# Channel mixing of a recurrent layer: rectifier and square on one engine, and the place of six weight casts

### What is the reference?

```python
h  = _ln(x, ln2_g, ln2_b)
h1 = _time_shift(h)
xk = h * cm_mix_k + h1 * (1.0 - cm_mix_k)
xr = h * cm_mix_r + h1 * (1.0 - cm_mix_r)
kc = jnp.square(jax.nn.relu(xk @ cm_Wk))     # 1024 -> 4096
rc = jax.nn.sigmoid(xr @ cm_Wr)
x  = x + rc * (kc @ cm_Wv)                   # 4096 -> 1024
...
out = x_in + s * silu(experts(xn))           # s is the x above
```

### Which lines change?

ScalarE rectifies in the PSUM bank itself, waits for that, and squares from the bank into `kc`; the bank is freed by the square. The `rel` tiles, the semaphore `kc_ok` and VectorE's `squares` go. TensorE's second product waits for the bank's `free` semaphore instead of `kc_ok`. The waits that guard `kc` against its readers move to ScalarE. VectorE does the statistics and rows of the next chunk in one block, at the head of a chunk. On GpSimd's queue the cast of a chunk is issued once the chunk's first `cwk` bank is full, ahead of its eight scatters.

```diff
-    rel = [at(f"rel{i}", [P, 2, C2], F32, (124 + 2 * i) * KB + 4128) for i in range(2)]
...
             for q2 in range(8):
-                for j in range(8):
-                    bk, nth = fill["cwk", q2, 2 * j]
-                    e.wait_ge(full[bk], nth + 1)
-                    t, k = 4 * q2 + j // 2, j % 2
-                    e.indirect_dma_start(slots, bass.IndirectOffsetOnAxis(ap=dest[:, t, k:k + 1], axis=0),
-                                         tokid[:, t:t + 1], None).then_inc(scat_st, 16)
+                bk, nth = fill["cwk", q2, 0]
+                e.wait_ge(full[bk], nth + 1)
                 if q2 > 0 and n_moe < len(moe):
                     bw, w, ei = moe[n_moe]
                     e.dma_start(bw[P * ei:P * (ei + 1), :],
                                 w[P * ei:P * (ei + 1), :]).then_inc(cast_moe, 16)
                     n_moe += 1
+                for j in range(8):
+                    bk, nth = fill["cwk", q2, 2 * j]
+                    e.wait_ge(full[bk], nth + 1)
+                    t, k = 4 * q2 + j // 2, j % 2
+                    e.indirect_dma_start(slots, bass.IndirectOffsetOnAxis(ap=dest[:, t, k:k + 1], axis=0),
+                                         tokid[:, t:t + 1], None).then_inc(scat_st, 16)
...
                         if g == 0 and kk % 2 == 0:
-                            e.wait_ge(kc_ok, 16 * q + kk // 2 + 1)
+                            bk2, nth2 = fill["cwk", q, kk // 2]
+                            e.wait_ge(free[bk2], nth2 + 1)
...
                 for j in range(16):
-                    f = 16 * q + j
                     bk, nth = fill["cwk", q, j]
                     e.wait_ge(full[bk], nth + 1)
-                    if f >= 2:
-                        e.wait_ge(kc_ok, f - 1)
-                    e.activation(flat(rel[f % 2][:]), ps[bk][:], AF.Relu).then_inc(free[bk], 1)
+                    if j == 0:
+                        if q == 0:
+                            e.wait_ge(x1_st[1], 48)
+                        else:
+                            bk2, nth2 = fill["cwv", q - 1, 3]
+                            e.wait_ge(full[bk2], nth2 + 1)
+                    e.activation(ps[bk][:], ps[bk][:], AF.Relu).then_inc(a_seq, n.up())
+                    e.wait_ge(a_seq, n.n)
+                    e.activation(flat(kc[:, 2 * j:2 * j + 2, :]), ps[bk][:], AF.Square).then_inc(free[bk], 1)
                     if more and j == 9:
                         rstd2(q + 1)
                     if more and j == 14:
...
-            def squares(q, j):
...
-                e.tensor_tensor(kc[:, 2 * j:2 * j + 2, :], rel[f % 2][:], rel[f % 2][:],
-                                ALU.mult).then_inc(kc_ok, 1)
-
...
-                for j in range(16):
-                    squares(q, j)
-                    if more and j == 4:
-                        stats2(q + 1, 0)
-                    if more and j == 8:
-                        stats2(q + 1, 1)
-                    if more and j == 11:
-                        rows2(q + 1)
-                    if q == 0 and j == 8:
-                        token_weights()
+                if q == 0:
+                    token_weights()
+                if more:
+                    stats2(q + 1, 0)
+                    stats2(q + 1, 1)
+                    rows2(q + 1)
                 mixed_out(q, 0)
```

More of the change, by code:

```diff
@@ L329, in build_nc @@
         tb2_ok, xm2_ok = sem("tb2_ok"), sem("xm2_ok")
-        kc_ok = sem("kc_ok")
         xg_ld = [sem(f"xg_ld{i}") for i in range(2)]
@@ L388, in gpsimd_program @@
             for q2 in range(8):
+                bk, nth = fill["cwk", q2, 0]
+                e.wait_ge(full[bk], nth + 1)
+                if q2 > 0 and n_moe < len(moe):
+                    bw, w, ei = moe[n_moe]
+                    e.dma_start(bw[P * ei:P * (ei + 1), :],
+                                w[P * ei:P * (ei + 1), :]).then_inc(cast_moe, 16)
+                    n_moe += 1
                 for j in range(8):
@@ L394, in gpsimd_program @@
                                          tokid[:, t:t + 1], None).then_inc(scat_st, 16)
[L395 to L399, removed]
             e.wait_ge(scat_st, 16 * 2 * NT)
@@ L1206, in mixed2 @@
                                     ALU.add).then_inc(xm2_ok, 1)
-            def squares(q, j):
[L1209 to L1213, removed]
-                    e.wait_ge(full[bk], nth + 1)
-                bk, nth = fill["cwk", q, j]
-                e.wait_ge(free[bk], nth + 1)
-                e.tensor_tensor(kc[:, 2 * j:2 * j + 2, :], rel[f % 2][:], rel[f % 2][:],
-                                ALU.mult).then_inc(kc_ok, 1)
             def mixed_out(q, g):
```

### What does the profiler show before the change?

How to read it: one execution, slowest core, us unless ns; L and a number is a source line. 1 busy time by engine, 2 the same in 40 slices (tenths; PEclk the granted TensorE clock), 3 DMA queues, 4 the chain that set the end, 5 groups by cost and what they waited for, 6 DMA issues and landing times.

```text
span 3449.7 us, 47343 instructions; the slowest of 8 cores (3420.6 to 3449.7 us)
## 1 busy us (share of the span) xinstructions
PE 2763.0 (80%) x17507; PEld 1697.8 (49%) x17697; DVE 1418.0 (41%) x2516; ACT 1071.3 (31%) x1725; POOL 317.3 (9%) x335
## 2 busy tenths in 40 slices
PE   4676677777578888889999999999999999999600
PEld 1232222323245555556766766666666666666400
DVE  5778787887633333333443431111111111111277
ACT  4644555454323333333343321111111111111111
POOL 0000000000011111110000001111111111111241
PEclk9777776777889999999999999999999999999855
DMA  9997888786626657651001026336345353361499
GB/s 184 104 141 99 134 135 128 122 110 116 232 59 71 80 74 79 75 68 44 32 26 50 25 86 208 134 128 209 122 166 184 109 210 133 130 226 38 132 321 315
DMA packets 76479, 434.25 MB, mean 126 GB/s; under 512 B 15888, under 2 KB 16016, under 8 KB 67872
## 3 DMA queue, kind: packets, MB, share of 16 engines
q0 software_dynamic: 32672, 274.36, 40.3%
q1 hardware_dynamic: 43584, 156.85, 14.2%
HBM read 639.22 MB, written 165.22 MB: 233 GB/s over the span
## 4 chain that ended last, share of the span: by engine, by line
PE 60%; DMA 16%; DVE 12%; issue 9%; ACT 2%; DVEq 0%; SPq 0%; ACTq 0%; POOL 0%; POOLq 0%
PE ps L700 16%; PE ps L716 15%; PE ps L673 10%; PE ps L659 8%; DMA s_f<-x 8%; PE ps L572 5%; DMA y<-cx 3%; PE ps L539 2%; PE ps L638 2%; DMA x_f<-xc 1%; DMA Wr_s<-Wr 1%; DVE xm_k L986 1%; DVE xm_r L986 1%; DVE bnst L956 1%; DVE ngc L1007 1%
## 5 line engine op out<-in xcount | busy, mean ns | idle before, releaser
L659 PE MATMUL ps<-xk,cwk 128*128 128x256 bf16 x4096 | 466.6, 277 | 112.5 <-ACT rel L901 112.5
L700 PE MATMUL ps<-xT,w1s 128*128 128x256 bf16 x4992 | 554.2, 273 | 1.2 <-DVE xT L1333 1.2
L716 PE MATMUL ps<-w2s,he 128*128 128x512 bf16 x2418 | 534.5, 379 | 12.6 <-issue 10.5
L700 PEld LDWEIGHTS ps<-xT,w1s 128*128 128x128 bf16 x4992 | 489.9, 98 | 67.2 <-issue 1.3
L659 PEld LDWEIGHTS ps<-xk,cwk 128*128 128x128 bf16 x4096 | 405.6, 99 | 170.9 <-issue 115.2
L920 ACT ACTIVATE he<-ps 128x512 bf16<-128x512 f32 x312 | 186.3, 597 | 966.6 <-PE ps L700 966.6
L673 PE MATMUL ps<-cwv,kc 128*128 128x512 bf16 x2000 | 444.4, 379 | 2.5
L716 PEld LDWEIGHTS ps<-w2s,he 128*128 128x128 bf16 x2496 | 241.5, 98 | 293.3 <-issue 7.8
L673 PEld LDWEIGHTS ps<-cwv,kc 128*128 128x128 bf16 x2048 | 199.7, 98 | 237.9
L1344 DVE CAST yo<-ps 128x512 bf16<-128x512 f32 x156 | 96.9, 683 | 508.1 <-PE ps L716 508.1
L1217 DVE TENSOR_TENSOR kc<-rel 128x512 bf16<-128x512 f32 x256 | 173.6, 688 | 280.5 <-ACT rel L901 244.1
(11 more groups left out here) (190 smaller groups left out, 2628.5 us busy)
## 6 DMA issues: line engine op xcount, KB each, us to landing
bw<-w POOLq DMA_DIRECT2D x16, 4096.0 KB
ys<-yo SPq DMA_DIRECT2D x39, 512.0 KB, 3.9
x_f<-xc SPq DMA_DIRECT2D x8, 2048.0 KB, 7.2
x<-x_f SPq DMA_DIRECT2D x32, 512.0 KB, 3.8
s_f<-x SPq DMA_DIRECT2D x32, 512.0 KB, 4.3
cx<-x SPq DMA_DIRECT2D x32, 512.0 KB, 15.9
cs<-s_f SPq DMA_DIRECT2D x32, 512.0 KB, 18.8
y<-cx SPq DMA_DIRECT2D x32, 512.0 KB, 16.7
```

The source lines that it names most:

```text
L659: m = e.matmul(ps[bk][:, C2 * f:C2 * (f + 1)], cwk[j // 4][:, kk, col:col + P], xk2[:, kk, :], start=(kk == 0), stop=(kk == 7))
L700: m = e.matmul(ps[bk][:, 256 * f:256 * (f + 1)], w1s[i][:, j // 2, kk, col:col + P], xT[i][:, kk, :], start=(kk == 0), stop=(kk == 7))
L716: m = e.matmul(ps[4 + 2 * tt + nh][:], he[:, kk, P * tt:P * (tt + 1)], w2s[i][:, kk, 512 * nh:512 * (nh + 1)], start=(kk == 0), stop=(kk = ...
```

### What were the times without the change?

| | before |
|---|---|
| time, median of 3 | 3468.46 us (3437.75 to 3612.27) |
| profiled execution | 3451.27 us, span 3449.7 us |
| span of the cores | 3420.6 to 3449.7 us |
| busy over the span: PE, DVE, ACT, POOL | 80%, 41%, 31%, 9% |
| 935 to 1565 us: PE busy | 510.6 of 630 us |
| 1565 to 2055 us: PE busy | 485.3 of 490 us |
| granted clock, 1215 to 1285 us and 1705 to 1775 us | 0.92, 1.00 |
| chain that ended last, share of PE, DMA, DVE | 60%, 16%, 12% |

### Did it help?

Run time went down by 1.0%.

The changed kernel takes 3397.64 us in the median of four runs (3392.21 to 3422.86). The ratio to the kernel before is 0.9898, with a 95% interval of 0.9858 to 0.9939. The ratio leaves out executions in a slower state, which lift the median of before in that comparison to 3454.62 us; the others of before lie near 3,438 us, so the change saves some 35 us (21 to 49).

What follows compares the result with a forecast made beforehand. TensorE was taken to bound channel mixing, waiting 112.5 us, mostly because casts block a store. A 95 us gain less 25 gave 70 us; from a 3,468 median and 3,451 profiled, it predicted 3,390 us, range 3,345 to 3,460.

Steps and rivals of the forecast that it cites:

- about 24 was forecast: Channel mixing: six casts start a whole first-product phase earlier, about 24 us.
- What bounds the stage: Channel mixing: TensorE bounds it but waits 112.5 us for the rectifier, mostly through a 0.5 MB store behind a 4 MB cast.
- Six chunks give 95 us: Channel mixing's six chunks with a cast: nearly all of 6 x 15.8 = 95 us comes back.
- 54 us for a cast: Channel mixing: with 54 us for a cast, the blocked store lands roughly 11 us after its issue instead of 37.
- ScalarE keeps up, and the copies come later: First product: ScalarE's 2 x 0.60 us fits TensorE's 1.8 us a bank; later copies cost 11 us over fifteen chunks.
- The 3 to 4 us for two buffered banks lost at the first chunk: Channel mixing's first chunk: its wait stays and loses two buffered banks, costing 3 to 4 us.
- A load that is still slow costs 5 to 10 us: Channel mixing: some load will still be slow, so another 5 to 10 us is taken off the gain.
- a rival in up to six chunks that ends near 3,560 us: Second-half load slips behind the cast; ScalarE stops some 30 us a chunk, 180 us; slower by over 2% had 0.08.
- Squares off VectorE, so that a late load holds up nothing before the tenth bank: Channel mixing: squares leave VectorE, so a late load holds nothing up before ScalarE's tenth bank; no separate size given.

### Why was the prediction half right?

The main cause of the measured outcome: issued some 27 us sooner (43.3 us ahead of the next chunk's first store in place of 16.6; about 24 was forecast), the six weight casts no longer hold up the next chunk's first store and load until after their statistics are wanted, so a chunk with a cast takes 64.6 us instead of about 80; but on the slowest core a load went out 3 to 4 us behind a cast twice (a slip), and cost 32.0 and 27.3 us each time (96.6 and 91.9 us against 64.6). Six cores gained 79 to 100 us, one with a single such slip 60, and the core that sets the time 39. One wait that keeps each cast behind that load took the changed kernel from a ratio of 0.9898 to 0.9798, and a cast issued 5.2 us sooner gave 3508.8 us in its one run, with every chunk that holds a cast at 82 to 104.

**What bounds the stage: right.** A store blocked by a 4 MB cast, not the work of ScalarE or VectorE, made the chunks 79.8 us long. With the casts moved and nothing else, one core's span was 3308.3 us, where it had been 3424.0.

**Six chunks give 95 us: right for six cores.** Chunk lengths with a cast fell to 64.6 us in 45 of 48 cases; the fourteen chunks of core 0 sum to 86.6 us less, and its span with them. The forecast had 54 us for a cast, and from that 11 us until the store behind it lands. On three cores, whose casts took 46.0 to 53.5 us, the load behind that store went out after 8.9 to 13.5 us; on core 0, whose casts took 38.7 to 42.9, after 5.8 to 7.1; on core 6 once after 17.5.

**ScalarE keeps up, and the copies come later: right.** Rectifier and square are 0.58 and 0.60 us, and TensorE waits 16.2 us for the transposed rows' copies in fifteen chunks instead of 6.9; a chunk without a slip is 0.6 us longer (64.6 against 64.0), 9 us over the stage, where 11 were reckoned. The 3 to 4 us for two buffered banks lost at the first chunk can't be told: TensorE stopped there for 20.9 to 34.2 us on the eight cores before and for 23.8 to 29.9 after.

**A load that is still slow costs 5 to 10 us: this term failed.** Forecast was a saving of 61 us from the profiled execution, 70 by the sum, whose deductions add up to 19 to 25 us and were taken at 25; by the ratio it was 35. The slips cost core 7 the difference between 905.0 and 964.3 us of chunks, 59 us. The prediction did see the slip, with some 30 us for one, which 27 to 39 bear out, but priced it apart from the sum, as a rival in up to six chunks that ends near 3,560 us. Three slips in 48 (32.0, 27.3 and 38.5 us) are 12 us a core on the mean, near the term; yet the time is the slowest core's, and with eight cores the chance that one of them slips counts, not the mean. That the predicted 3,390 us stands close to 3397.64 is partly luck: it started from 3,451 and 3,468, while the kernel before took 3433 to 3439 us in six of its seven runs beside the experiments; 61 us off those would be some 3,377.

**Squares off VectorE, so that a late load holds up nothing before the tenth bank: the words held, the worth did not.** With the squares on ScalarE and the casts in their old place the kernel took 3480.2 us, 1.24% more than before. On its slowest core the loads of the two halves had come 41 and 56 us after the first-half store, and ScalarE stood at its tenth bank from 38 us on. The casts' place alone gave a ratio of 0.9936 (0.9914 to 0.9957); together they gave 0.9898 (0.9858 to 0.9939), and these intervals overlap.

### What carries over to other kernels?

When a large background transfer shares engines with small ones on the path, place it by an order that holds, a wait on the small transfer's semaphore, and not by a bank that happens to fill a microsecond later; a margin of 1.3 us at most was lost by 3 us or more in 3 of 48 cases and cost 27 to 39 us each time. Count such rare events for the slowest core, and not as a mean. And moving work to a free engine was worth nothing here while the wait behind it was for data that both engines need.

### What did the runs show of the hardware?

- Two queues moved equal numbers of packets, 32 and 32 in 10 us, with 32 KB in one's packet and 4 KB in the other's: a 0.5 MB load with 4 KB packets took 42.8 us beside a 4 MB cast on core 7 of the changed kernel. Alone such a load took 3 to 4 us.
- That load was counted as landed at 1115.70 us, though its core's DMA engines had a share of 0.00 from 1110 on. Its cast landed at 1113.1, and in all three slips of that kernel the load landed 2.4 to 2.7 us behind its own cast. The Trainium skill, "DMA: Bandwidth & Descriptors", section "Queues, rings and completion order", says that an engine's completion signal follows all its earlier writes, those of other queues too; that would tie the load to the end of the cast, and these landings agree, but no run here took the two apart.
- A 4 MB cast has no fixed time. In the channel mixing of the changed kernel the casts landed 34.1 to 54.0 us after their issue: 36.2 to 38.6 on core 5, 48.0 to 53.5 on core 3. In the kernel before they took 46.7 to 50.3 us on cores 0 and 3, and the load behind the blocked store went out 2.9 to 6.2 us after the cast had landed. With the casts issued 5.2 us sooner, the first cast of core 6 landed after 52.3 us, and the load behind the caught store went out 53.6 us after the cast's issue (1060.60 - 1007.03). So the 54 us that the prediction took for a cast are the cast and the few us until the store behind it has landed. Why casts differ so between cores was not looked into.
- There is no sharp line for the slip. In the changed kernel four loads went out 0.07 to 0.18 us behind their cast and their chunks took 64.6 us, though one of them landed only 15.0 us after its issue. With the casts alone moved one 0.24 us behind gave a chunk of 74.5 us, and even one 0.02 us behind gave 89.0. The five loads more than 3 us behind, in both kernels, gave 81.1 to 103.1.
- In the wait of core 7 the granted clock was 0.50 (1100 to 1117 us, TensorE without work) and 1.00 from 1125 on; the other two slips show 0.50 before TensorE restarts too. That is the low of its two levels, 1.2 GHz, after TensorE had stood from 1090 on.
